# Float products with values in fp32 on four column tiles, value pairs for the quantised ones, another transfer order, one pass's keys earlier

## What was changed

- Passes 0, 1, 5 and 6: each head is one fp32 product with 32 columns of values as the stationary side (16 values, a one that yields the sum of the probabilities, 15 zeros) and 128 columns of transposed probabilities moving. The four heads of a chunk go to the four 32-column tiles. The result has features on the partitions: ScalarE copies each half (lift), TensorE transposes it back (back, two 128x128 transposes), and the division is done by halves (share). The splitting of probabilities and of values is gone, and the reduction over value parts too. The transposed probabilities of chunks 1 and 3 leave PSUM by ScalarE, those of chunks 0 and 2 by VectorE; in pass 1 all by VectorE.
- Passes 2 and 3: the values are held as pairs of heads, 64 columns each, and a product writes one 32-column tile instead of all 128 columns.
- Transfers: x of batch 0 comes second, and the weights of the keys, queries and values of pass 0 come as three transfers of 0.26 MB, in this order. Identity, constants of features, the batch mask and the head rows are issued by ScalarE. Ahead of the end of the first query weights stood 1.28 MB, and now 0.92 MB with all four of ScalarE's.
- The keys and values of pass 5 are made after pass 3 and not after pass 4.
- The order of the steps is another one throughout. 28 products whose results nobody reads stand in it, and 23 before.

```diff
-1clear 0restof0 0restof0 0ctx_turn 0stats_ctx 0aggr_ctx 0square_ctx 0ctx_keep 0eps_ctx 0power_ctx 0clear 0ctx_norm
-0norm_keep 0norm_turn 0restof0 1restof0 0k 1stats_ctx 1aggr_ctx 0stats_x 1ctx_turn 0k_keep0 1square_ctx 0aggr_x
...
+0clear 1clear 0ctx_turn 0stats_ctx 0aggr_ctx 0square_ctx 0eps_ctx 0power_ctx 0restof0 0norm_keep 0stats_x 1restof0
+0aggr_x 0ctx_norm 0square_x 0norm_turn 0eps_x 0power_x 1restof0 0norm 0ctx_keep 0dve_take 0turn 0k 0act_take 0consts
...
+        self.weighted = mask == "weights"
+
+    def taken_by_act(self, c):
+        return not self.quantised and not self.weighted and c in TAKEN_BY_ACT
...
-    stages = ("mask0 mask1 mask2 mask3 score0 score1 max0 clamp0 exp0 max1 clamp1 exp1 flip0 max2 clamp2 first0 evac0 exp2 "
-              "flip1 max3 clamp3 values0 first1 evac1 exp3 flip2 values1 first2 evac2 flip3 values2 first3 evac3 values3").split()
-    left_out = ([] if p.parts else ["first"]) + ([] if p.mask else ["mask", "clamp"])
-    return [stage for stage in stages if stage.rstrip("0123") not in left_out]
+    stages = ("mask1 mask3 mask0 mask2 score0 score1 max0 clamp0 exp0 max1 clamp1 exp1 flip0 max2 clamp2 evac0 exp2 "
+              "flip1 max3 clamp3 values0 evac1 exp3 flip2 values1 evac2 flip3 values2 evac3 values3").split()
+    left_out = [] if p.mask else ["mask", "clamp"]
+    stages = [stage for stage in stages if stage.rstrip("0123") not in left_out]
+    return [stage.replace("evac", "first") if stage.startswith("evac") and p.taken_by_act(int(stage[-1])) else stage for stage in stages]
...
+    if t == BEFORE_GATES:
+        stages += keys_and_values(t + 2)
+    elif takes_context(t + 1) and t != BEFORE_GATES + 1:
+        stages += keys_and_values(t + 1)
...
-        v_raw = pair(sb, "v_raw", [P, D], F32)
-        v_rest = pair(sb, "v_rest", [P, D], F32)
-        v_space = pair(sb, "v_space", [P, 2, H, VP], BF16)
-        v_float = pair(sb, "v_float", [P, H, VA], F32)
-
-        v_wide = pair(sb, "v_wide", [P, 2, KT, HT * (P + DH)], BF16)
+        v_float = pair(sb, "v_float", [P, H, STRIP], F32)
+
+        v_pairs = pair(sb, "v_pairs", [P, 2, H // 2, 2 * STRIP], BF16)
...
+        heads_out = pair(sb, "heads_out", [P, HALVES, D], F32)
...
-        def pv(b):
-            return bank(b, 0)[:, 0:H * VA].rearrange("p (h e) -> p h e", e=VA)
-
-        def pv_parts(b, half):
-
-            return bank(b, 2 * half)[:, 0:HALF * VP].rearrange("p (h e) -> p h e", e=VP)
-
-        def softmax_sums(a, b, half):
-
-            return pv_parts(b, half)[:, :, VP - 1] if a.parts else pv(b)[:, :, DH]
+        def pv(b, half):
+
+            return bank(b, 2 * half)[:, 0:D]
+
+        def pv_tokens(b, half):
+
+            return bank(b, 2 * half)[:, D:2 * D].rearrange("p (n e) -> p n e", e=STRIP)
+
+        def softmax_sums(b, half):
+            return pv_tokens(b, half)[:, :, SUMS]
...
             sp.dma_start(ctx_tok[0], dram["ctx_1024"][0]).then_inc(ctx_loaded[0], 16)
-            sp.dma_start(ident[:, :], dram["ident"]).then_inc(ident_loaded, 16)
-            sp.dma_start(fvec[:, :], dram["feature_constants"]).then_inc(features_loaded, 16)
-
-            sp.dma_start(weights[:, 0, 1:3, :, :], dram["attention_weights"][:, 0, 1:3, :, :]).then_inc(first_loaded, 16)
+            sp.dma_start(x[0][:, :], dram["x"][0]).then_inc(x_loaded[0], 16)
+            sp.dma_start(weights[:, 0, 1, :, :], dram["attention_weights"][:, 0, 1, :, :]).then_inc(keys_loaded, 16)
+            sp.dma_start(weights[:, 0, 0, :, :], dram["attention_weights"][:, 0, 0, :, :]).then_inc(weights_loaded[0], 16)
+            sp.dma_start(weights[:, 0, 2, :, :], dram["attention_weights"][:, 0, 2, :, :]).then_inc(values_loaded, 16)
             sp.dma_start(ctx_tok[1], dram["ctx_1024"][1]).then_inc(ctx_loaded[1], 16)
-            sp.dma_start(head_rows[:, :], dram["head_rows"]).then_inc(head_rows_loaded, 16)
-            sp.dma_start(x[0][:, :], dram["x"][0]).then_inc(x_loaded[0], 16)
-            sp.dma_start(weights[:, 0, 0, :, :], dram["attention_weights"][:, 0, 0, :, :]).then_inc(weights_loaded[0], 16)
             sp.dma_start(x[1][:, :], dram["x"][1]).then_inc(x_loaded[1], 16)
-            sp.dma_start(batch_mask[:, :], dram["mask_BxS2_bf1"].rearrange("b s -> (b s)").partition_broadcast(P)).then_inc(batch_mask_loaded, 16)
             sp.dma_start(delta[:, :], dram["delta_constants"].partition_broadcast(P)).then_inc(consts_loaded, 16)
             sp.dma_start(weight_mask[:, :], dram["mask_1x1xSxS2_if1"].rearrange("a b q k -> (a b q) k")).then_inc(consts_loaded, 16)
             sp.dma_start(pair_mask[:, :], dram["mask_SxS_bk1"]).then_inc(consts_loaded, 16)
...
+            def source_ready(a, b):
+
+                if a.kv == "self":
+                    pe.wait_ge(h_ready[b], KT * (PASSES.index(a) + 1))
+                elif a.kv == "normed ctx":
+                    pe.wait_ge(norm_turned[b], 1)
+                else:
+                    pe.wait_ge(ctx_turned[b], 1)
...
-                pe.wait_ge(prob_evac[b], NC * a.index + c + 1)
+                if a.taken_by_act(c):
+                    pe.wait_ge(probT_by_act[b], taken_before(a, c, True) + 1)
+                else:
+                    pe.wait_ge(probT_by_dve[b], taken_before(a, c, False) + 1)
                 if c == 0:
                     pe.wait_ge(v_ready[b], a.index + 1)
                 for slot in range(c * CH, (c + 1) * CH):
                     h = head_at(slot)
                     if a.quantised:
-                        kt, i = h // HT, h % HT
-                        last = pe.matmul(attT_out(b)[:, kt * S:(kt + 1) * S], v_wide[b][:, a.index % 2, kt, i * P:(i + 1) * P],
-                                         probT_q[b][:, slot, :], start=(slot == 0), stop=(i == HT - 1), skip_group_check=True)
-                    elif a.parts:
-
-                        for i in range(2):
-                            last = pe.matmul(pv_parts(b, slot // HALF)[:, slot % HALF, :], probT_parts[b][:, i, slot, :], v_parts_of(a, b)[:, h, :],
-                                             start=(i == 0), stop=(i == 1))
+                        kt, m = h // HT, h % HC
+                        last = pe.matmul(attT_out(b)[c * STRIP:(c + 1) * STRIP, kt * S:(kt + 1) * S],
+                                         v_pairs_of(a, b)[:, h // HC, m * STRIP:(m + 1) * STRIP], probT_q[b][:, slot, :],
+                                         start=(m == 0), stop=(m == HC - 1))
                     else:
-                        last = pe.matmul(pv(b)[:, slot, :], probT[b][:, slot, :], v_float[b][:, h, :], start=True, stop=True)
+                        j = slot % CH
+                        last = pe.matmul(pv(b, c // 2)[j * STRIP:(j + 1) * STRIP, c % 2 * S:(c % 2 + 1) * S],
+                                         v_float[b][:, h, :], probT[b][:, slot, :], start=True, stop=True)
                 last.then_inc(pv_done[b], 1)
 
+            def back(t, half, b):
+
+                a = PASSES[t]
+                pe.wait_ge(lifted[b], HALVES * FLOAT.index(a.index) + half + 1)
+                for c in range(2):
+                    last = pe.transpose(bank(b, 2 * half)[:, D + c * P:D + (c + 1) * P], heads_out[b][:, half, c * S:(c + 1) * S], ident[:, :])
+                last.then_inc(backed[b], 1)
...
+                if g == 0 and f.gated and not gates:
+
+                    pe.wait_ge(k_ready[b], KT * (PASSES[t + 1].index + 1))
+                    pe.wait_ge(v_ready[b], PASSES[t + 1].index + 1)
...
+            act.dma_start(ident[:, :], dram["ident"]).then_inc(ident_loaded, 16)
+            act.dma_start(fvec[:, :], dram["feature_constants"]).then_inc(features_loaded, 16)
+            act.dma_start(batch_mask[:, :], dram["mask_BxS2_bf1"].rearrange("b s -> (b s)").partition_broadcast(P)).then_inc(batch_mask_loaded, 16)
+            act.dma_start(head_rows[:, :], dram["head_rows"]).then_inc(head_rows_loaded, 16)
...
-                act.activation(probT_parts[b][:, 0, heads_slice(c), :], heads_of(chunk_bank(b, c)), ACT.Identity,
-                               scale=PROB_SCALE).then_inc(probT_first[b], 1)
+                act.activation(probT[b][:, heads_slice(c), :], heads_of(chunk_bank(b, c)), ACT.Identity).then_inc(probT_by_act[b], 1)
+
+            def lift(t, half, b):
+
+                a = PASSES[t]
+                act.wait_ge(pv_done[b], NC * a.index + (half + 1) * NC // HALVES)
+                act.activation(heads_out[b][:, half, :], pv(b, half), ACT.Identity).then_inc(lifted[b], 1)
...
-                    dve.memset(v_float[b][:, :, DH:VA], 1.0)
-                    for par in range(2):
-                        dve.memset(v_space[b][:, par, :, VP - 1:VP], 1.0)
+                    dve.memset(v_float[b][:, :, SUMS:SUMS + 1], 1.0)
+                    dve.memset(v_float[b][:, :, SUMS + 1:STRIP], 0.0)
...
-                    dve.tensor_copy(v_diagonal_of(a, b), v_int[b][:, :].rearrange("p (t j e) -> p t j e", t=KT, e=DH)).then_inc(v_ready[b], 1)
```

(107 more changed lines are left out.)

219 lines of the change are left out of this document (109 added, 110 removed).

## The program it belongs to

```python
# x: 16 batches x 128 tokens x 256 features; context of the same shape; 16 heads of 16 features; all float32
def attention(q_in, kv_in, mask):                       # passes 0, 1, 2, 3, 5, 6
    Q, K, V = heads(q_in @ Wq + bq), heads(kv_in @ Wk + bk), heads(kv_in @ Wv + bv)
    scores = einsum('bhqd,bhkd->bhqk', Q, K) * 16 ** -0.5
    # pass 0: batch mask; pass 1: mask, and exp is multiplied by the mask; pass 6: causal mask
    probs = softmax(scores)                              # passes 2, 3: Q, K, V and probs rounded to 8 bits (quantised)
    return einsum('bhqk,bhkd->bhqd', probs, V) @ Wo + bo
x = rmsnorm(x + attention(rmsnorm(x), rmsnorm(ctx), batch_mask))        # pass 0, float
x = layernorm(x + attention(x, ctx, weight_mask))                       # pass 1, float
h = layernorm(x); x = x + attention(h, h)                               # pass 2, quantised
x = x + attention(layernorm(x), ctx)                                    # pass 3, quantised
h = layernorm(x) @ w1 + b1; x = x + (h[:, :1024] * gelu(h[:, 1024:])) @ w2 + b2   # pass 4
x = x + attention(layernorm(x), ctx)                                    # pass 5, float
h = layernorm(x); x = x + attention(h, h, causal_mask)                  # pass 6, float
x = x + gelu(layernorm(x) @ w1 + b1) @ w2 + b2                          # pass 7
```

## Where the time went without the edit

| what | before |
|---|---|
| time, median of 3 runs | 216.64 us (216.57 to 217.0) |
| time of the profiled execution | 216.46 us |
| its span, core 0 | 214.7 us, granted TensorE clock 0.897 |
| spans of the other cores | 207.9 to 214.2 us |
| TensorE busy | 175.5 us (82%) |
| VectorE busy | 152.3 us (71%) |
| ScalarE busy | 110.6 us (52%) |
| GpSimd busy | 60.4 us (28%) |
| chain that ended last | TensorE 57%, VectorE 24%, ScalarE 7%, GpSimd 5%, issue 5% |

### Profiler output for the unedited kernel

The page is one execution under the profiler, slowest core; times in us unless marked ns, Lnnn a source line. Parts: engine busy times, 40 slices in busy tenths (PEclk is TensorE's granted clock), DMA queues, the critical chain, the costliest instruction groups (busy, mean ns, idle before and its releaser), DMA issues.

```text
span 214.7 us, 3690 instructions; the slowest of 8 cores (207.9 to 214.7 us)
## 1 busy us (share of the span) xinstructions
PE 175.5 (82%) x1320; PEld 140.4 (65%) x1320; DVE 152.3 (71%) x426; ACT 110.6 (52%) x374; POOL 60.4 (28%) x80
## 2 busy tenths in 40 slices
PE   3289398899999968476597679999998898778985
PEld 0166286667899647255385479889886666558884
DVE  3845959998735486889979864773789868996310
ACT  3104645836620137985493379005966826983540
POOL 8712600103001132528036055032134202701210
PEclk9999769999855596969858879999999999999999
DMA  4999999995000000000000000000000000000000
GB/s 102 247 243 266 342 328 264 353 277 193 3 0 0 0 2 0 3 0 2 0 5 0 0 2 3 0 0 3 0 0 5 0 0 3 2 0 3 0 24 24
DMA packets 5810, 14.47 MB, mean 67 GB/s; under 512 B 1056, under 2 KB 4128, under 8 KB 4768
## 3 DMA queue, kind: packets, MB, share of 16 engines
q1 hardware_dynamic: 5792, 14.24, 22.6%
HBM read 13.98 MB, written 0.26 MB: 66 GB/s over the span
## 4 chain that ended last, share of the span: by engine, by line
PE 57%; DVE 24%; ACT 7%; POOL 5%; issue 5%; DVEq 0%; POOLq 0%
PE ps L731 10%; PE ps L584 8%; PE ps L746 6%; PE ps L718 6%; PE ps L682 5%; DVE neg_max_raw L1040 5%; PE ps L702 5%; PE ps L667 5%; ACT prob L836 4%; POOL v_wide L1246 3%; PE ps L647 3%; DVE z L1012 2%; DVE probT L1071 2%; PE ps L694 2%; DVE probT L1083 2%
## 5 line engine op out<-in xcount | busy, mean ns | idle before, releaser
L1199 POOL TENSOR_TENSOR rstd<-var_eps,power 128x1 f32<-128x1 f32 x20 | 11.8, 590 | 104.4 <-DVE var_eps L957 71.6
L836 ACT ACTIVATE prob<-ps,neg_max 128x128 f32<-128x128 f32 x128 | 35.0, 401 | 7.8 <-DVE neg_max L1051 7.5
L833 ACT ACTIVATE prob<-ps,neg_max,d_score 128x128 f32<-128x128 f32 x64 | 28.3, 468 | 7.7 <-DVE neg_max L1049 7.7
L1040 DVE TENSOR_REDUCE neg_max_raw<-ps 128x4 f32<-128x512 f32 x40 | 26.5, 684 | 4.7 <-PE ps L667 4.7
L731 PE MATMUL ps<-hT,w 128*128 128x128 f32 x192 | 24.9, 289 | 1.5 <-DVE hT L1023 0.8
L731 PEld LDWEIGHTS ps<-hT,w 128*128 128x128 f32 x192 | 23.8, 203 | 2.5 <-issue 2.3
L1235 POOL TENSOR_TENSOR prob<-prob,prob_scale 128x512 f32<-128x512 f32 x16 | 17.5, 1096 | 23.3 <-DVE prob_scale L1064 23.3
L682 PE MATMUL ps<-ident,prob 128*128 128x128 f32 x128 | 21.8, 308 | 1.7 <-ACT prob L836 1.7
L584 PE MATMUL ps<-hT,weights 128*128 128x128 f32 x128 | 20.2, 310 | 3.1 <-ACT hT L809 1.6
L584 PEld LDWEIGHTS ps<-hT,weights 128*128 128x128 f32 x128 | 18.4, 220 | 5.1 <-issue 4.8
L809 ACT ACTIVATE hT<-ps,fvec 128x128 f32<-128x128 f32 x14 | 6.4, 460 | 29.7 <-PE ps L622 29.7
(11 more groups left out here) (119 smaller groups left out, 335.3 us busy)
## 6 DMA issues: line engine op xcount, KB each, us to landing
weights<-in_attention_weights SPq DMA_DIRECT2D x5, 1024.0 KB, 17.4
w<-in_L_xattn_ff_w SPq DMA_DIRECT2D x1, 2048.0 KB, 25.9
w<-in_L_xattn_w SPq DMA_DIRECT2D x2, 1024.0 KB, 18.5
rvec<-in_row_constants SPq DMA_DIRECT2D x1, 1664.0 KB, 11.6
w<-in_L_xattn_ff_w SPq DMA_DIRECT2D x1, 1024.0 KB, 28.9
weights<-in_attention_weights SPq DMA_DIRECT2D x1, 512.0 KB, 5.6
weights<-in_attention_weights SPq DMA_DIRECT2D x2, 256.0 KB, 6.1
prob<-in_ctx SPq DMA_DIRECT2D x2, 128.0 KB, 3.8
```

Of the source, the lines that this page charges most:

```text
L833: last = act.activation(prob[b][:, h, :], src, ACT.Exp, bias=bias, scale=d_score[:, i:i + 1], accum_out=sums[b][:, h:h + 1])
L836: last = act.activation(prob[b][:, h, :], src, ACT.Exp, bias=bias)
L1040: dve.tensor_reduce(dst[b][:, hs], heads_of(chunk_bank(b, c)), AX_X, ALU.max, negate=True).then_inc(done[b], 1)
L1199: pool.tensor_tensor(rstd[b][:, :], var_eps[b][:, :], power[:, :], ALU.pow).then_inc(rstd_done[b], 1)
```

## On the chip

Change in run time: -7.1%.

| what | before | after |
|---|---|---|
| time, median | 216.6 us (216.53 to 217.0, 4 runs) | 201.49 us (200.44 to 202.24, 4 runs) |
| ratio | | 0.9293, 95% interval 0.9236 to 0.9351 |
| profiled execution | 216.46 us, span 214.7 us (core 0) | 201.83 us, span 200.0 us (core 3) |
| spans of the cores | 207.9 to 214.7 us | 195.5 to 200.0 us |
| granted clock of the cores | 0.895 to 0.943 | 0.974 to 0.991 |

What follows compares the result with a forecast made beforehand. The prediction took TensorE, with its clock, to bound the kernel where the float attentions change. It summed 2 - 1.5 + 4 + 1.5 + 1.5 = 7.5 us of gain to 209.2 us, range 202.5 to 217 us.

Steps and rivals of the forecast that it cites:

- The terms that the sum had outside pass 1, 2 us net: Whole kernel: 2 us for VectorE's lighter load, minus 1.5 us for the longer tail, plus 1.5 us for earlier query weights.
- Four column tiles overlap: Products of probabilities with values: four heads take 0.30 to 0.35 us, 32 such groups about 10.5 us.
- The transposes back, forecast at 7.6 us: Float attentions: 32 new transposes on TensorE, at 0.24 us, add 7.6 us.
- TensorE's work on these products stayed level, as said: Float attentions: TensorE's work stays near 18 us, about 8 us less in the weighted one, about 7 us more elsewhere.
- The forecast way to a slower kernel: Column tiles do not overlap: 128 heads cost 28 us, not 10.5; kernel near 221 us; chance of slower 0.15.
- Pass 1, 4 us of work and 1.5 us of clock: Weighted attention, TensorE-bound: 4 us counted of 8 us less work, 1.5 us of core 0's 6.8 us lag for shorter half-speed stretches.
- the 8 us by which TensorE's products were to shrink: Weighted attention: TensorE's work falls by about 8 us, of which 4 us were counted as gain.
- Less work on VectorE, 2 us, against a longer tail, 1.5 us: VectorE loses half of 15.6 us eviction and the reduction: 2 us gained; ScalarE copy and transposes before division: 1.5 us lost.
- Transfers, 1.5 us: Kernel start: first query weights have about 0.36 MB less ahead, 2.2 us at 167 GB/s, 1.5 us of it counted.
- Early keys of one pass, 0: Early keys and values of one pass only fill a gap, counted as 0.

## Looking back

### Why the prediction was wrong in size

The main cause, as measured, is a new order of the steps, which pays only together with the new products. Neither half brings the gain.

| | old products | new products |
|---|---|---|
| old order | 216.6 us | 220.1 us |
| new order | 235.0 us (lowest of four) | 201.5 us |

(The two on the right and the lower left have the new transfers, worth 1 to 2 us.) By stages, from one end of batch 1 to the next, on the slowest core of the profiled execution, us:

| | to the end of pass 0 | pass 1 | passes 2 and 3 | passes 4 to 6 | pass 7 |
|---|---|---|---|---|---|
| old kernel | 47.2 | 27.3 | 64.6 | 61.3 | 11.7 |
| new products in the old order | 49.0 | 22.6 | 66.7 | 65.7 | 11.7 |
| new order, old products but for pass 1 | 50.1 | 21.4 | 64.3 | 78.4 | 12.5 |
| new kernel | 38.6 | 21.4 | 64.0 | 61.0 | 12.5 |

The largest part, 8.6 us, lies in pass 0, and it needs the order: with the new products in the old order pass 0 ended no earlier than before. The new order lets batch 1 end pass 0 3 us behind batch 0 and not 11 us behind. The second part, 5.9 us, lies in pass 1, and there the new products bring 4.7 us in the old order too, nearly all of it by the clock. Behind pass 1 the net is nothing. With the new order only up to the end of pass 1, and the old one behind, the kernel took 207.7 us: two thirds of the order's effect (12.4 of 18.6 us) lie there.

The prediction was 209.2 us with a range of 202.5 to 217 us; 201.49 us came, 15.1 us gained and not 7.5 us. The step that failed is the order of the steps, which the sum left out, that is, put at nothing without a reason. The runs showed 18.6 us in its place: the new kernel with the old order put back took 220.1 us and not 201.5 us. The terms that the sum had outside pass 1, 2 us net, stood against 8.6 us in pass 0 and nothing behind pass 1. The direction was right by luck to that extent: with the products and transfers that were priced, but in the old order, the kernel was no faster than before. Point by point:

- **Four column tiles overlap: right.** Forecast were 0.30 to 0.35 us for four heads, and 0.34 us came. The transposes back, forecast at 7.6 us, took 6.5 us. TensorE's work on these products stayed level, as said (18.4 to 17.4 us). The forecast way to a slower kernel, tiles that do not overlap, did not occur.
- **Pass 1, 4 us of work and 1.5 us of clock: the sum came out, the split did not.** 5.5 us were forecast, and pass 1 of batch 1 fell by 5.9 us. But the work was mis-sized: the 8 us by which TensorE's products were to shrink leave out the transposes back (with 8 of the 32, at the forecast prices, it is 6.3 us), and 5.4 us were measured, of which little was worth time. A core of the old kernel with only 3.4 us at half clock in this pass took 22.1 us for it, and with the new products in pass 1 alone all cores took 22.0 to 22.5 us; the slowest core of the old kernel, 17.1 us at half clock, took 27.3 us. So the clock is 5 us here and the work under 1 us: that the sum fits is luck. The new products in pass 1 alone took the old kernel to 213.7 us, 3 us and not 5, as part was lost again behind pass 1. In the new order the work counts for more: with the old products of pass 1 alone put back the new kernel took 211.0 us, 9.5 us more, and pass 1 took 24.6 us on a core with clock 0.974 and 32.3 us on one with 0.934, against 21.4 us; about 3 us are the products and up to 8 us more the clock.
- **Less work on VectorE, 2 us, against a longer tail, 1.5 us: wrong as prices of their own.** In the old order, with all new products and the new transfers the kernel took 220.1 us, and with pass 1's alone 213.7 us; of the 6.4 us 1.6 us are lost in pass 0 and 4.4 us in passes 5 and 6, more than the 1.5 us of the tail. In the new order, the old products of passes 0, 5 and 6 (with the quantised ones) cost 30.7 us. VectorE lost 22.3 us of work, GpSimd 19.7 us, and what that is worth depends on the order.
- **The order of the steps: not priced at all.** The whole list was replaced, and the prediction took it as given. What could have been read before: TensorE stood still for 3.4 us at 22 to 25.6 us, waiting for constants that VectorE made behind maxima, and batch 1 ended pass 0 11.3 us behind batch 0.
- **Transfers, 1.5 us: the size may be right, the wait was not the one that was named.** With the old transfers the new kernel took 202.9 us, 1.4 us more, within the noise. The forecast had the first query weights come earlier; but in the old kernel they landed at 9.7 to 12.6 us and were used only from 16.1 us on, so nothing waited for them. There the first projections waited, until 10.9 us, behind VectorE's normalisation of the context, which took 4.00 us beside GpSimd's clearing of the wide values and takes 0.35 us now. In the new kernel they begin when the key weights are there, at 7.7 to 11.5 us by core.
- **Early keys of one pass, 0: not tried alone.** From the end of pass 1 on, the net is 0 (137.6 and 137.5 us), with VectorE's lighter load, the new order, more unread products, the longer tail, the early keys and less time at half clock (10.2 and not 21.0 us in passes 2 and 3) all in it. With the old order there, keys late, it is 6.6 us longer.

What stays open: which of the moved steps in passes 0 and 1 gives how much. The early constants, the closeness of the batches and the earlier start were seen in the traces, not tested one by one. Behind pass 1 the order's 6.2 us hold the early keys and the 13 more unread products of passes 2 and 3 as well, whose effect on the clock was not separated. Nor was an order tuned for the old products with close batches tried, so that 235 us is what this order costs them, not the best that they can do; about 3 us of it in pass 0 may come from where GpSimd clears the wide values, as an instruction of VectorE begun beside that lasted 3.2 us; no run took this out. The 17 us that the old products lose in passes 4 to 6 have nothing of that.

### What to carry to other kernels

When two chains share engines in a fixed order, price a change of products together with the order: fewer copies on one engine for each chunk may be worth nothing in the old order and a lot in another. Before pricing instructions, compare when each chain ends its stages; a chain that trailed by 11 us while TensorE waited 3.4 us for side work was the place where most was gained here. Where the cores of one execution differ by their clock, read a fast and a slow core of the same instructions side by side, stage by stage: the difference within a stage is what the clock is worth, while whole spans also differ by when the first transfers land. And where two kernels start a step at the same time, look at what each waited for: here one waited for VectorE and the other for a transfer.

### What the runs showed of the hardware

- Products of 17 and of 32 moving fp32 columns past a 128x128 stationary side took the same: 10.8 and 10.9 us for 32 heads. In and behind them TensorE fell to half of its full clock (1.2 of 2.4 GHz) for up to 27.3 us at a stretch in some cores and for 3.4 us or not at all in others, in the same execution and with the same instructions, although it was busy (10.00 of 10 us at clock 0.50).
- Four fp32 products on four column tiles, 128 rows and 32 columns each with 128 moving columns, took 0.34 us of busy time against 0.22 us for one full one.
- With the products on column tiles in pass 1 the long stretches at half clock in that pass were gone: the kernel after has none over 3.4 us on the slowest core of its profiled execution and none over 6.8 us on any. What decides between a long and a short stretch was not found; the number of moving columns, 17 or 32, does not.
- While GpSimd cleared 128x4608 bf16 values (3.94 us), an instruction of VectorE that normalises 128x256 fp32 values took 4.00 us and ended 0.14 us after the clearing; for the other batch, with nothing cleared beside it, it took 0.35 us.
